# Flamingo block on one core: the second FFN in groups of two row tiles, its steps moved among the engines' queues, and keys awaited by head

## The chip, the cores and the metric

One core of a Trainium2 chip runs the whole program in one launch. The metric is the device time in microseconds, the median of the runs shown. Before the change it is 1502.17 us (three runs, 1498.61 to 1502.75).

## What is computed

x has 2048 rows of 512 (batch 8, 256 rows each), ctx the same shape. Four steps, each with its own gate:

```
x = x + tanh(g_xattn[0]) * wkv(layernorm(x), ctx)               # recurrence along the rows
x = x + tanh(g_ffn[0]) * bit_ffn(layernorm(x), w1, w2)          # 512 -> 2048 -> 512, quantized
x = x + tanh(g_xattn[1]) * attention(layernorm(x), ctx, Wq, Wkv, Wp)
x = x + tanh(g_ffn[1]) * ffn(layernorm(x), w1, w2, w3)

# attention: 16 heads of 32; q, k, v rounded to 127 steps of their largest; all 2048 keys
attn = softmax(q @ k.T);  attn = round(attn / (max(attn) / 255)) * max(attn) / 255;  out = attn @ v @ Wp + bp
# ffn: ternary weights, 512 -> 1408 -> 512
hidden = sigmoid(x @ q(w1).T) * (x @ q(w2).T);  out = hidden @ q(w3).T
```

## The kernel before

There are 16 row tiles of 128 rows (NT). Four stages follow each other with a barrier between: loading, the recurrence with keys and values (to some 240 us), the first FFN with the queries (to 501 us), and attention_and_ffn, which holds the attention, its projection and the second FFN. The change touches the last, and the end of SyncE's program (SP) in the one before.

**The attention runs in slots.** A unit is one head of one row tile; there are UNITS = 256, and slot s begins unit s. Each engine's program is a loop over the same slots, written out; within a slot it does what is due, in the order of the program text, and engines wait for each other by semaphores alone. For unit u: TensorE makes the scores in two halves of 1024 keys (scores, L1408). VectorE scales each half into SS and takes its minimum (evict, L1537). GpSimd makes the bias (L1624), ScalarE the exponential in 8 bits, 0 to 255 (weights, L1724). Two slots later VectorE transposes it in 32-bit words (turn, L1546), SP stores it to e_scratch and loads it back in another order (L1360, L1367). Four slots later GpSimd unpacks it to fp16 (unpack, L1633), six slots later TensorE weighs the values with it (weigh, L1421; the first unit of each tile is weighed one slot later, beside the second).

When the 16 units of a tile are done its outputs are divided, turned, projected with fp32 products (L1433, L1443, L1444, slots 25 to 27 after its first unit) and added to X (gain, L1651, slot 29). Statistics (L1558), the factor and the shift on GpSimd follow at slot 33.

**The FFN goes in groups of four tiles** (GROUP = 4, WINDOW = 64 slots). Each tile's rows are normalized on GpSimd (L1682), turned on TensorE (L1455) and kept as a high fp16 part (ScalarE, L1755) and a low one (VectorE, keep_low_rows, L1574). From slot UP_AT = 88 of a group there are 11 steps j (HC1, one per 128 hidden columns) of four slots: eight gate products and then eight up products, the stationary operand the weights and the moving one 512 columns, the four tiles' rows. Each half slot issues two (up, L1480). ScalarE takes tanh of the gate into HF, the [128, 512] tile VM (L1763, slot 4j+1, behind the exponential). VectorE's hide (L1567) multiplies with up, slot 4j+4. ScalarE copies the high part to fp16 (L1769, slot 4j+3), and GpSimd subtracts for the low part (L1674, slot 4j+4, behind the unpacking). HF and the halves of pG are single: gate j waits for tanh j-1, up j for hide j-1, tanh j for low j-1.

Then down, in two pairs of tiles at slots DOWN_AT = 135 and 143, seven slots each (PAIR = 8 with the one that finishes): the hidden columns stationary, w3's columns moving, 44 products of 512 columns a pair (L1497). VectorE's finish adds the result to X (L1583) and SP stores the tile.

Weights of the FFN come from DRAM through eight places of 128 KB. An up load takes two places and is issued six slots ahead, a down load one and four slots ahead. Each waits until the product that last read its place is done (load_up L1342, load_down L1348, used). SP does all of this in its own slot loop, behind the store and the load of e_scratch. The last slot is SLOTS = 345; up of the fourth group is in slots 280 to 323.

The stage before ends with SP's waits: on the keys (kt_in, 16 loads of 512 KB issued at L794 and L798, the last twelve when the last FFN product is done), on the q_scratch stores (L786, waited for at L806), and on others.

Of the kernel before, what the change touches and what calls it, by code (L numbers as in the profile page):

```python
# [680 lines left out]
def bit_ffn_and_queries(nc, g, w12, w3, Wq, bq, bp, kt_scratch, v_scratch, q_scratch, x_scratch, up_scratch, down_scratch):  # L681
# [15 lines left out]
    with ExitStack() as ctx:  # L697
# [30 lines left out]
        kt_in, wq_in, bq_in, bp_in, bp_blank, x_out = (t.sem(k) for k in ("kt_in", "wq_in", "bq_in", "bp_in", "bp_blank", "x_out"))  # L728
# [26 lines left out]
        def _(sp):  # L755
# [20 lines left out]
            for n in steps:  # L776
# [27 lines left out]
            sp.wait_ge(kt_in, HEADS * 16)  # L804
# [380 lines left out]
GROUP = 4  # L1185
# [19 lines left out]
SLOTS = DOWN_AT + 2 * PAIR + (NT // GROUP - 1) * WINDOW + 2  # L1205
# [11 lines left out]
def attention_and_ffn(nc, g, Wp, q_scratch, x_scratch, e_scratch, up_scratch, down_scratch, out):  # L1217
# [6 lines left out]
    with ExitStack() as ctx:  # L1224
# [14 lines left out]
        HF = g.VM  # L1239
# [3 lines left out]
        XT = g.X[:, KEPT:KEPT + DC, :].rearrange("p s n -> p (s n)").bitcast(F16).rearrange("p (v c n) -> p v c n", v=2, c=DC)  # L1243
# [19 lines left out]
        gated, upped, tanhed, hidden, drawn, final = (  # L1263
            t.sem(k) for k in ("gated", "upped", "tanhed", "hidden", "drawn", "final"))
# [27 lines left out]
        def up_due(s):  # L1292

            grp, r = divmod(s - UP_AT, WINDOW)
            return (grp, r // 4, r % 4) if 0 <= grp < NT // GROUP and r < 4 * HC1 else None

        def down_due(s, half):

            grp, r = divmod(s - DOWN_AT, WINDOW)
            pair, r = divmod(r, PAIR)  # L1300
            if not 0 <= grp < NT // GROUP or pair > 1 or r == PAIR - 1:
                return []
            step, count = 2 * r + half, 2 * HC1
            return [(grp, pair, i // 2, i % 2) for i in range(step * count // STEPS, (step + 1) * count // STEPS)]

        def up_position(grp, j):
            return 4 * HC1 * grp + 2 * j

        def down_position(grp, pair, j):
            return 4 * HC1 * grp + 2 * HC1 + pair * HC1 + j  # L1310

        def loads_on(position):

            return sum(p % (4 * HC1) >= 2 * HC1 or p % 2 == 0 for p in range(position, -1, -PLACES))
# [6 lines left out]
        def used(position):  # L1321

            grp, r = divmod(position, 4 * HC1)
            if r < 2 * HC1:
                return upped, grp * HC1 + r // 2 + 1
            return drawn, 2 * grp * HC1 + r - 2 * HC1 + 1

        @block.sync
        def _(sp):
# [14 lines left out]
            def load_down(grp, pair, j):  # L1344

                position = down_position(grp, pair, j)
# [6 lines left out]
            for s in range(SLOTS):  # L1353
# [21 lines left out]
                for half in range(2):  # L1375
                    for grp, pair, j, i in down_due(s + DOWN_AHEAD, half):
                        if i == 0:
                            load_down(grp, pair, j)
# [4 lines left out]
                for pair in range(2):  # L1383
                    grp = at_slot(s, DOWN_AT + (pair + 1) * PAIR - 1, WINDOW, NT // GROUP)
                    if grp is not None:
                        for i in range(2):
                            q = grp * GROUP + 2 * pair + i
                            sp.wait_ge(final, q + 1)
                            sp.dma_start(out[:, q, :], X[:, q % KEPT, :]).then_inc(stored[q % KEPT], 16)
# [4 lines left out]
        def _(pe):  # L1394
            misc_read = []

            def scores(u, half):
# [62 lines left out]
            def up(grp, j, part, half):  # L1460

                which, c = part // 2, part % 2 * 2 + half
                n = grp * HC1 + j
                if part == 0 and half == 0:
# [404 lines left out]
```

## Time and profile before

| | us |
|---|---|
| median of three runs | 1502.17 |
| the profiled execution, its own time | 1501.82 |
| its span, first to last instruction | 1500.0 |
| first eviction of the attention starts | 504.8 |
| last eviction of the attention ends | 1378.9 |
| mean granted TensorE clock | 0.88 of full |

Busy shares are of the span. The attention stage is two thirds of it, so a share of the whole says little of either; stretches are read below by windows, and single slots by the start times of VectorE's instructions. An instruction's start may fall before the end of the one ahead of it on its engine, as the pipeline overlaps them. Spans on GpSimd are rough.

### The profile page before, as it was taken

To read this page: it belongs to the slowest core of one execution; us is meant where nothing else is said; L and a number is where in the kernel's file an instruction comes from. 1 tells how busy PE (TensorE), PEld (TensorE's weight loads), DVE (VectorE), ACT (ScalarE), POOL (GpSimd) and SP (SyncE) were. 2 spreads that over 40 slices of the span, in tenths; PEclk is the share of its full clock that TensorE was granted. 3 is DMA by queue.
4 is the path that set the end of the run, shared out by engine and by line. 5 is a ranking of instruction groups with operands and counts; after the bars stand their busy time and mean duration, and the time that the engine had idled before them with its cause. 6 is when DMAs were issued, how large, how long until landed. Compare 5 with 4: busy or idle time off the path is not lost.

```text
span 1500.0 us, 24334 instructions
## 1 busy us (share of the span) xinstructions
PE 1167.3 (78%) x8240; PEld 566.4 (38%) x8240; DVE 1233.3 (82%) x2128; ACT 988.8 (66%) x1161; POOL 830.2 (55%) x824
## 2 busy tenths in 40 slices
PE   3878874699995288777878878888878888878896
PEld 1344442355552023233334334444434444433442
DVE  5899997678874399999999999899999899997120
ACT  3959975889993276766666776666776666776130
POOL 5444542011120267777777787777777777777320
PEclk9989996799998556677669999999999999999898
DMA  7745726515547255555555555675565665565322
GB/s 280 264 142 154 230 81 230 178 48 147 148 151 284 92 178 176 177 172 170 170 174 184 181 183 171 191 222 186 188 196 167 197 219 188 188 193 176 101 92 92
DMA packets 282398, 261.01 MB, mean 174 GB/s; under 512 B 59041, under 2 KB 225953, under 8 KB 279458
## 3 DMA queue, kind: packets, MB, share of 16 engines
q1 hardware_dynamic: 270306, 255.13, 53.1%
q10 hardware_dynamic: 11968, 4.33, 1.1%
q8 instruction: 66, 1.08, 0.3%
q14 instruction: 58, 0.48, 0.1%
HBM read 162.80 MB, written 96.60 MB: 173 GB/s over the span
## 4 chain that ended last, share of the span: by engine, by line
POOL 39%; issue 17%; PE 6%; DVE 3%; ACT 0%; DMA 0%; POOLq 0%; SPq 0%; DVEq 0%; ACTq 0%
POOL at_ET L1633 29%; POOL at_nbias L1624 4%; PE at_pG L1497 3%; PE at_pG L1480 2%; POOL at_HT L1674 2%; DVE at_SS L1537 2%; POOL at_ON L1642 1%; DVE at_EW L1546 1%; POOL at_OT L1682 1%; POOL at_rstd L1662 0%; POOL X L1651 0%; DMA at_wp<-in_Wp 0%; POOL at_wp L1618 0%; DVE X L1583 0%; ACT at_E L1724 0%
## 5 line engine op out<-in xcount | busy, mean ns | idle before, releaser
L1724 ACT ACTIVATE at_E<-at_SS,at_nbias 128x2048 uint8<-128x2048 f32 x256 | 512.6, 2002 | 265.5 <-POOL at_nbias L1624 265.2
L1537 DVE TENSOR_SCALAR_CACHE_REDUCE at_SS<-at_pS,NQS 128x1024 f32<-128x1024 f32 x512 | 634.5, 1267 | 47.7 <-PE at_pS L1408 46.2
L1633 POOL CAST at_ET<-at_EP 128x2048 f16<-128x2048 uint8 x256 | 484.0, 1891 | 13.2
L1408 PE MATMUL at_pS<-KT,at_QT 128*128 128x512 bf16 x1024 | 366.2, 445 | 124.1 <-DVE at_SS L1537 94.5
L1421 PEld LDWEIGHTS at_pO<-VI,at_ET 128*128 128x128 f16 x4096 | 170.1, 100 | 266.5 <-POOL at_ET L1633 155.5
L1421 PE MATMUL at_pO<-VI,at_ET 128*128 128x32 f16 x4096 | 184.4, 181 | 75.0 <-POOL at_ET L1633 54.4
L1480 PE MATMUL at_pG<-X 128*128 128x512 f16 x704 | 201.7, 388 | 1.9 <-DVE X L1574 1.9
L1546 DVE STREAM_TRANSPOSE at_EW<-at_E 128x512 uint32<-128x512 uint32 x256 | 180.9, 706 | 9.4 <-ACT at_E L1724 9.4
L1624 POOL TENSOR_SCALAR at_nbias<-at_low 128x1 f32<-128x1 f32 x256 | 74.1, 289 | 206.9 <-DVE at_SS L1537 197.2
L1408 PEld LDWEIGHTS at_pS<-KT,at_QT 128*128 128x128 bf16 x1024 | 71.8, 101 | 211.0 <-DVE at_SS L1537 133.5
L1497 PE MATMUL at_pG<-X,at_HT 128*128 128x512 f16 x352 | 96.2, 407 | 12.8 <-DVE X L1583 8.4
L1480 PEld LDWEIGHTS at_pG<-X 128*128 128x128 f16 x704 | 68.5, 99 | 88.7 <-issue 12.5
L1040 POOL TENSOR_SCALAR fq_moments<-fq_moments 128x1 f32<-128x1 f32 x16 | 3.6, 224 | 167.2 <-DVE fq_moments L1138 167.2
L364 POOL TENSOR_TENSOR KT<-KT,mx_C 128x512 f32<-128x512 f32 x32 | 47.3, 1498 | 61.9 <-ACT KT L427 61.9
L1674 POOL TENSOR_TENSOR at_HT<-VM,at_HT 128x512 f16<-128x512 f32 x44 | 50.9, 1156 | 38.2 <-ACT at_HT L1769 38.2
L1444 PE MATMUL at_pM<-at_wp,at_OT 128*128 128x512 f32 x128 | 69.1, 622 | 0.0
L527 PE MATMUL mx_pV<-mx_wkv,mx_CV 128*128 128x512 f32 x128 | 68.2, 683 | 0.0
L822 PE MATMUL fq_pH<-KT,fq_XT 128*128 128x512 f16 x256 | 61.2, 391 | 7.1 <-ACT KT L964 6.0
L1150 DVE TENSOR_REDUCE fq_small<-KT 128x1 f32<-128x2048 f32 x16 | 36.6, 2286 | 36.6 <-ACT KT L964 36.6
L586 DVE TENSOR_TENSOR_SCAN KT<-mx_decays,KT 128x255 f32<-128x255 f32 x64 | 59.0, 962 | 6.0 <-POOL KT L364 6.0
L842 PE MATMUL fq_pO<-KT 128*128 128x512 f16 x256 | 59.5, 387 | 0.0
L876 PE MATMUL fq_pQ<-fq_wq,fq_XCT 128*128 128x512 f32 x128 | 58.0, 595 | 1.8 <-ACT fq_XCT L980 1.8
(210 smaller groups left out, 1648.7 us busy)
## 6 DMA issues: line engine op xcount, KB each, us to landing
e_scratch<-at_EW SPq DMA_DIRECT2D x256, 256.0 KB, 2.1
at_EP<-e_scratch SPq DMA_DIRECT2D x256, 256.0 KB, 3.0
fq_raw<-in_w SPq DMA_DIRECT2D x24, 704.0 KB, 5.4
VI<-in_w SPq DMA_DIRECT2D x16, 1024.0 KB, 6.2
X<-up_scratch SPq DMA_DIRECT2D x44, 256.0 KB, 3.1
X<-down_scratch SPq DMA_DIRECT2D x88, 128.0 KB, 2.8
kt_scratch<-mx_KTS SPq DMA_DIRECT2D x16, 512.0 KB, 4.5
KT<-kt_scratch SPq DMA_DIRECT2D x16, 512.0 KB, 8.3
```

Source lines behind the costliest of these rows:

```text
L527: ins = nc.tensor.matmul(out[:], rows(c), wkv[:, c, columns:columns + D], start=False, stop=(c == DC - 1))
L1408: ins = nc.tensor.matmul(pS[:, half, 512 * w:512 * w + 512], QT[:, i, :], g.KT[:, head_of(u), lo:lo + 512], start=True, stop=True)
L1421: ins = nc.tensor.matmul(o, ET[:, u % RING, k // 4, k % 4, :], g.VI[:, k, h * HD:(h + 1) * HD], start=(k == 0), stop=(k == NT - 1))
L1444: ins = nc.tensor.matmul(pM[:], OT[:, c, :], wp[:, c, :], start=False, stop=(c == DC - 1))
L1480: ins = nc.tensor.matmul(pG[:, which, :], weights, XT[:, v, c, :], start=(c + v == 0), stop=(c + v == DC))
L1497: ins = nc.tensor.matmul(pG[:, i, :], HT[:, v, j, row:row + P], place(position), start=(j + v == 0), stop=(j + v == HC1))
L1537: nc.vector.tensor_scalar(SS[:, u % RING, half * HALF:(half + 1) * HALF], pS[:, half, :], g.NQS[:, q, h:h + 1], None, ALU.mult, ALU.min, a ...
L1546: nc.vector.transpose(EW[:, u % 2, :], E[:, u % 2, :].bitcast(U32)).then_inc(turned, 1)
L1624: nc.gpsimd.tensor_scalar(nbias[:, h:h + 1], low[:, h, 0:1], low[:, h, 1:2], LN255, ALU.min, ALU.add).then_inc(biased, 1)
L1633: nc.gpsimd.tensor_copy(ET[:, r].rearrange("p g k (a j) -> p g k a j", a=4), EP[:, r].bitcast(U8).rearrange("p (a g j k) -> p g k a j", a= ...
L1674: nc.gpsimd.tensor_tensor(HT[:, 1, j, :], HF[:], HT[:, 0, j, :], ALU.subtract).then_inc(hlow, 1)
L1724: nc.scalar.activation(E[:, u % 2, :], SS[:, u % RING, :], ACT.Exp, bias=nbias[:, h:h + 1], scale=-1.0, accum_out=total[:, q % 2, h:h + 1] ...
```

## The change

- GROUP is 2 and WINDOW 32: eight groups of two tiles. Up takes two slots a step j (gate in the first, up in the second; eight products of 256 columns a slot, four a half), from slot 56 of a group's window. Down is one pair, seven slots from slot 81, with finish at slot 88.
- pG and HF are used by turns, j % 2: bank j % 2 holds gate and up of step j, 256 columns each. Up j waits for hide j-2, tanh j for low j-2. tanh waits for the whole step, gate and up.
- On ScalarE tanh (slot 2j+2) and the high copy (2j+3) stand ahead of the exponential of their slot; hide is in slot 2j+3, low in slot 2j+3 behind the bias and ahead of the unpacking. finish stands ahead of each eviction of its slot.
- Up weights are loaded for each group, so 88 times and not 44; down 88 times as before. A group has 34 positions in the eight places, one of them empty.
- SP no longer waits for the keys. TensorE waits for the first four heads' keys at unit 0, and for the others in threes at units 1, 5, 9 and 13; the loads are issued in that order.

```diff
@@ bit_ffn_and_queries, SP
-                        sp.dma_start(g.KT[:, h, :], kt_scratch[:, h, :]).then_inc(kt_in, 16)
+                        sp.dma_start(g.KT[:, h, :], kt_scratch[:, h, :]).then_inc(g.first_keys_in, 16)
...
-                    for h in range(HEADS // 4, HEADS):
-                        sp.dma_start(g.KT[:, h, :], kt_scratch[:, h, :]).then_inc(kt_in, 16)
+                    for k in range(4):
+                        for h in range(HEADS // 4 + k, HEADS, 4):
+                            sp.dma_start(g.KT[:, h, :], kt_scratch[:, h, :]).then_inc(g.keys_in[k], 16)
...
-            sp.wait_ge(kt_in, HEADS * 16)
@@ constants
-GROUP = 4
+GROUP = 2
-NORMALIZE_AT = (WINDOW + 2, WINDOW + 5 - 16, WINDOW + 14 - 32, WINDOW + 19 - 48)
-X_TURN_AT = (WINDOW + 4, WINDOW + 7 - 16, WINDOW + 16 - 32, WINDOW + 21 - 48)
+NORMALIZE_AT = (WINDOW + 15, WINDOW + 19 - 16)
+X_TURN_AT = (WINDOW + 17, WINDOW + 21 - 16)
 UP_AT = WINDOW + 24
-DOWN_AT = 2 * WINDOW + 7
+DOWN_AT = UP_AT + 2 * HC1 + 3
-SLOTS = DOWN_AT + 2 * PAIR + (NT // GROUP - 1) * WINDOW + 2
+SLOTS = DOWN_AT + PAIR + (NT // GROUP - 1) * WINDOW + 2
+SPAN = 3 * HC1 + 1
@@ tiles
-        HF = g.VM
+        HF = g.VM[:].rearrange("p (a n) -> p a n", a=2)
-        XT = g.X[:, KEPT:KEPT + DC, :]...
+        XT = g.X[:, KEPT:KEPT + DC // 2, :]...
@@ up_due, down_due, positions
-            return (grp, r // 4, r % 4) if 0 <= grp < NT // GROUP and r < 4 * HC1 else None
+            return (grp, r // 2, r % 2) if 0 <= grp < NT // GROUP and r < 2 * HC1 else None
...
-            pair, r = divmod(r, PAIR)
-            if not 0 <= grp < NT // GROUP or pair > 1 or r == PAIR - 1:
+            if not 0 <= grp < NT // GROUP or r >= PAIR - 1:
                 return []
...
-            return 4 * HC1 * grp + 2 * j
+            return SPAN * grp + 2 * j
...
-            return drawn, 2 * grp * HC1 + r - 2 * HC1 + 1
+            return drawn, grp * HC1 + min(r - 2 * HC1, HC1 - 1) + 1
@@ tensor, scores
+                if half == 0 and u == 0:
+                    pe.wait_ge(g.first_keys_in, HEADS // 4 * 16)
+                if half == 0 and u < HEADS and u % 4 == 1:
+                    pe.wait_ge(g.keys_in[u // 4], 48)
@@ tensor, up
-                        if grp:
-                            pe.wait_ge(final, grp * GROUP - 1)
-                    else:
-                        pe.wait_ge(tanhed, n)
-                if part == 2 and half == 0:
-                    if j == 0 and grp:
-                        pe.wait_ge(final, grp * GROUP)
-                    elif j:
-                        pe.wait_ge(hidden, n)
-                weights = place(up_position(grp, j), (2 * c + which) * P, P)
-                for v in range(2):
-                    ins = nc.tensor.matmul(pG[:, which, :], weights, XT[:, v, c, :],
-                                           start=(c + v == 0), stop=(c + v == DC))
-                if c == DC - 1:
-                    ins.then_inc((gated, upped)[which], 1)
+                    if j >= 2:
+                        pe.wait_ge(hidden, n - 1)
+                    elif grp:
+                        pe.wait_ge(final, (grp - 1) * GROUP + j + 1)
+                for c in range(2 * half, 2 * half + 2):
+                    weights = place(up_position(grp, j), (2 * c + which) * P, P)
+                    for v in range(2):
+                        ins = nc.tensor.matmul(pG[:, j % 2, which * GROUP * P:(which + 1) * GROUP * P], weights, XT[:, v, c, :],
+                                               start=(c + v == 0), stop=(c + v == DC))
+                if which and half:
+                    ins.then_inc(upped, 1)
@@ vector
-                dve.wait_ge(upped, n + 1)
                 dve.wait_ge(tanhed, n + 1)
-                nc.vector.scalar_tensor_tensor(out=HF[:], in0=HF[:], scalar=1.0, in1=pG[:, 1, :],
+                nc.vector.scalar_tensor_tensor(out=HF[:, n % 2], in0=HF[:, n % 2], scalar=1.0, in1=pG[:, j % 2, GROUP * P:],
                                                op0=ALU.add, op1=ALU.mult).then_inc(hidden, 1)
...
+                    grp = at_slot(s, DOWN_AT + PAIR - 1, WINDOW, NT // GROUP)
+                    if grp is not None:
+                        finish(grp * GROUP + half)
                     if s < UNITS:
                         evict(s, half)
...
-                        due = up_due(s - 4)
+                        due = up_due(s - 3)
                         if due and due[2] == 0:
                             hide(*due[:2])
@@ gpsimd
             for s in range(SLOTS):
                 if s < UNITS:
                     bias(s)
+                due = up_due(s - 3)
+                if due and due[2] == 0:
+                    keep_low_hidden(*due[:2])
...
-                due = up_due(s - 4)
-                if due and due[2] == 0:
-                    keep_low_hidden(*due[:2])
@@ scalar
-                act.wait_ge(gated, n + 1)
-                if n:
-                    act.wait_ge(hlow, n)
+                act.wait_ge(upped, n + 1)
+                if n >= 2:
+                    act.wait_ge(hlow, n - 1)
...
             for s in range(SLOTS):
+                due = up_due(s - 3)
+                if due and due[2] == 0:
+                    keep_high_hidden(*due[:2])
+                due = up_due(s - 2)
+                if due and due[2] == 0:
+                    tanh(*due[:2])
...
-                due = up_due(s - 1)
-                if due and due[2] == 0:
-                    tanh(*due[:2])
-                due = up_due(s - 3)
-                if due and due[2] == 0:
-                    keep_high_hidden(*due[:2])
```

## Rows read from the trace of the kernel before

**Rows 1.** The page: busy time of the engines, and the costliest group.
```profile
PE 1167.3 (78%) x8240; PEld 566.4 (38%) x8240; DVE 1233.3 (82%) x2128; ACT 988.8 (66%) x1161; POOL 830.2 (55%) x824
...
L1724 ACT ACTIVATE at_E<-at_SS,at_nbias 128x2048 uint8<-128x2048 f32 x256 | 512.6, 2002 | 265.5 <-POOL at_nbias L1624 265.2
```
**Rows 2.** Windows of one tile: evictions' busy time, granted clock, DMA share, GB/s.
```profile
504.80:559.70 54.90, 39.29 (x65) 0.56 0.45 146
559.70:610.10 50.40, 39.65 (x67) 0.70 0.56 176
610.10:661.30 51.20, 39.66 (x67) 0.70 0.55 172
...
820.00:874.60 54.60, 39.76 (x67) 1.00 0.58 182
...
929.10:988.50 59.40, 40.23 (x67) 0.91 0.65 201
```
**Rows 3.** Timeline of single slots, 874 to 892: start, us, engine.
```profile
874.57 1.28 DVE L1537 TENSOR_SCALAR_CACHE_REDUCE at_SS<-at_pS,NQS 128x1024 f32<-128x1024 f32 x1
...
875.11 0.29 POOL L1624 TENSOR_SCALAR at_nbias<-at_low 128x1 f32<-128x1 f32 x1
...
878.18 1.28 DVE L1537 TENSOR_SCALAR_CACHE_REDUCE at_SS<-at_pS,NQS 128x1024 f32<-128x1024 f32 x1
...
881.97 1.28 DVE L1537 TENSOR_SCALAR_CACHE_REDUCE at_SS<-at_pS,NQS 128x1024 f32<-128x1024 f32 x1
...
884.98 1.28 DVE L1537 TENSOR_SCALAR_CACHE_REDUCE at_SS<-at_pS,NQS 128x1024 f32<-128x1024 f32 x1
...
887.99 1.28 DVE L1537 TENSOR_SCALAR_CACHE_REDUCE at_SS<-at_pS,NQS 128x1024 f32<-128x1024 f32 x1
...
891.69 1.28 DVE L1537 TENSOR_SCALAR_CACHE_REDUCE at_SS<-at_pS,NQS 128x1024 f32<-128x1024 f32 x1
```
**Rows 4.** The chain of waits, 1392 to 1500: start, us, what.
```profile
1405.30 0.86 PE at_pM L1444 x2
...
1426.24 35.32 PE at_pG L1480 x160
...
1463.00 1.15 POOL at_HT L1674
...
1467.90 11.36 PE at_pG L1497 x44
...
1480.84 9.67 PE at_pG L1497 x44
```
**Rows 5.** Timeline and windows (PE, PEld, DVE, ACT, POOL, PEclk, DMA, GB/s) of the end.
```profile
1388.34 3.73 POOL L1633 CAST at_ET<-at_EP 128x2048 f16<-128x2048 uint8 x2
...
1378.90:1393.00 14.10, 8.00 (x114) 4.59 (x114) 4.03 (x8) 4.75 (x9) 12.77 (x12) 0.77 0.70 216
1393.00:1426.20 33.20, 28.29 (x114) 13.23 (x114) 5.83 (x10) 3.57 (x7) 6.73 (x9) 0.89 0.30 92
...
1464.25 0.60 ACT L1763 ACTIVATE VM<-at_pG 128x512 f32<-128x512 f32 x1 [1.32 <-POOL at_HT L1674]
```
**Rows 6.** Products of 128 columns, 429 us, and the loads of L1480.
```profile
429.40 0.61 PE L833 MATMUL fq_pHT<-fq_ident,KT 128*128 128x128 f16 x8
...
L1480 PEld LDWEIGHTS at_pG<-X x704: 95/98/152, 791.3 to 1464.6; 128*128 128x128 f16 x176
```
**Rows 7.** Waits of SP, 520 to 1400: total us, times, longest.
```profile
SPq L1348 <- PE at_pG L1497: 11.8, 7, 7.9
```
**Rows 8.** SP at the stage's boundary: its wait, its issues, the windows.
```profile
SPq L806 <- DMA q_scratch<-fq_QT: 6.5, 1, 6.5
...
475.00 19.57 SPq L786 DMA_DIRECT2D q_scratch<-fq_QT  x9
...
475.00:485.00 10.00, 0.40 (x4) 0.23 (x4) 1.44 (x4) 0.59 (x1) 0.00 (x0) 0.68 0.99 391
485.00:495.00 10.00, 0.00 (x0) 0.00 (x0) 0.00 (x0) 0.00 (x0) 0.00 (x0) 0.50 0.26 95
```

More of the change, by code:

```diff
@@ L1262, in attention_and_ffn @@
             t.sem(k) for k in ("powered", "widened", "rooted", "shifted", "xn", "x_turned", "xt"))
-        gated, upped, tanhed, hidden, drawn, final = (
-            t.sem(k) for k in ("gated", "upped", "tanhed", "hidden", "drawn", "final"))
+        upped, tanhed, hidden, drawn, final = (
+            t.sem(k) for k in ("upped", "tanhed", "hidden", "drawn", "final"))
         xhigh, hhigh, hlow = t.sem("xhigh"), t.sem("hhigh"), t.sem("hlow")
@@ L1375, in _ @@
                 for half in range(2):
-                    for grp, pair, j, i in down_due(s + DOWN_AHEAD, half):
+                    for grp, j, i in down_due(s + DOWN_AHEAD, half):
                         if i == 0:
-                            load_down(grp, pair, j)
+                            load_down(grp, j)
                 q = tile_due(s, HEADS + 1)
@@ L1382, in _ @@
                     sp.dma_start(X[:, q % KEPT, :], x_scratch[:, q - KEPT, :]).then_inc(x_in[q % KEPT], 16)
[L1383 to L1389, printed above, removed]
+                grp = at_slot(s, DOWN_AT + PAIR - 1, WINDOW, NT // GROUP)
+                if grp is not None:
+                    for q in range(grp * GROUP, grp * GROUP + GROUP):
+                        sp.wait_ge(final, q + 1)
+                        sp.dma_start(out[:, q, :], X[:, q % KEPT, :]).then_inc(stored[q % KEPT], 16)
             for k in range(KEPT):
@@ L1458, in turn_rows, with up @@
                     misc_read.append((xt, m + 1))
-            def up(grp, j, part, half):
-                which, c = part // 2, part % 2 * 2 + half
+            def up(grp, j, which, half):
                 n = grp * HC1 + j
-                if part == 0 and half == 0:
+                if which == 0 and half == 0:
                     position = up_position(grp, j)
@@ L1490, in down @@
                 if j == 0 and i == 0:
[L1491 to L1495 removed]
+                    pe.wait_ge(hlow, (grp + 1) * HC1)
                 for v in range(2):
[L1497 removed]
+                    ins = nc.tensor.matmul(pG[:, i, :], HT[:, v, j, i * P:(i + 1) * P], place(position),
                                            start=(j + v == 0), stop=(j + v == HC1))
@@ L1508, in _ @@
                         up(*due, half)
-                    for grp, pair, j, i in down_due(s, half):
-                        down(grp, pair, j, i)
+                    for grp, j, i in down_due(s, half):
+                        down(grp, j, i)
                     late = s - LAG
@@ L1598, in _ @@
                             statistics(q)
-                        due = up_due(s - 4)
+                        due = up_due(s - 3)
                         if due and due[2] == 0:
                             hide(*due[:2])
-                    for pair in range(2):
-                        grp = at_slot(s, DOWN_AT + (pair + 1) * PAIR - 1, WINDOW, NT // GROUP)
-                        if grp is not None:
-                            finish(grp * GROUP + 2 * pair + half)
                 m = group_tile_due(s - 1, X_TURN_AT)
```

38 lines of the change are left out of this document (18 added, 20 removed).

## The prediction

> **What bounds the kernel now.** I read the share of busy time first, then the attention stage tile by tile, then single slots, then the end of the chain of waits. VectorE is the busiest engine [rows 1], and the chain over the whole span passes most often through GpSimd's unpacking, which is merely the step that each unit goes through last. Neither tells what a slot of the attention costs. The windows of one tile do [rows 2]: 50.4 to 51.2 us for 16 units without the FFN (3.2 a slot), 54.6 with the products up beside it, 59.4 where both pairs of products down begin and a finish falls in. Single starts on VectorE show what a slot is made of [rows 3]: from one first eviction to the next it is 3.01 us where only the two evictions and the transpose stand (881.97 to 884.98), 3.61 with hide between (874.57 to 878.18), 3.79 with the statistics (878.18 to 881.97). VectorE goes straight from one instruction to the next, so in the loop **whatever is put on VectorE is paid for, and what stands on the other engines is not**, but for the slots with the output projection, where TensorE is late.
>
> The last eviction ends at 1378.9 and the span at 1500.0. **These 121.1 us are an end without attention**, where the FFN of the last four tiles stands nearly alone. Its chain [rows 4] is TensorE: products down of the group before, 35.3 us of products up (to the last tanh at 1464.25 it is 38.0), 11.4 and 9.7 us of down. The change bears on this stage most: the last group becomes two tiles.
>
> **The end, term by term** (from the 121.1 us). The schedule itself says what is left there: the attention is weighed by slot 262. Before, what remains is all of down of tiles 8 to 11 (slots 263 to 277), all of up and down of tiles 12 to 15. After: up of tiles 12 and 13 from slot 262 (4 of 11 columns of HT), their down (273 to 279), up and down of tiles 14 and 15. Up still starts at slot 280.
>
> 1. Draining the units, 1378.9 to 1392.7: five unpackings of 1.89 and what stands between them on GpSimd [rows 5]. One part low of 1.16 becomes two of some 0.65 (between half of 1.16 and all of it; its fixed part is at most the 0.29 of the bias instruction [rows 3]), one normalize of 0.77 moves out. 13.8 becomes 13.2.
> 2. From the last weighing to the end of the projection, 1392.7 to 1409.2, 16.5 us, is stretched by down. The work itself is a copy and the product with the inverse (1.9 with what lies between), four transposes, another copy (1.9), and five fp32 products of some 0.86 each (the chain has them so, with pieces of down between [rows 4]). With three halves of up (0.43 each) between: 1.9 + 1.9 + 4.3 + 1.3 = 9.4.
> 3. From there to up, 17.1 us: gain, statistics, normalize, the turned rows of tiles 14 and 15 with down between. After, GpSimd's gain stands behind the low part of a column that itself waits for ScalarE's copy (about 1 us more), then GpSimd normalizes tile 14, and the 44 products of down (9.5 us) run with the turning. I count 3.9 us to the first down, 11.5 for down and transposes, 0.9 for finish: 16.3.
> 4. Up, 38.0 us: 176 products of 512 columns at 216 ns (38.0 over 176; the chain shows 35.32 us of it [rows 4]). They become 176 of 256. No row has 256 columns. The bounds are 56 ns for 128 columns, each with its own load (8 in 0.61 us, the last taking 0.22, so 0.39 over 7) [rows 6], and 216 for 512; the line between gives 109 ns. So 19.2 (9.9 at the one bound, 38 at the other).
> 5. From the last up to down, 3.7 us (tanh 0.60 [rows 5], low 1.15 [rows 4], hide and high of some 0.65 between): 2.2 at 256 columns, though tanh then waits for both halves of its column. By line through 0.60 at 512 and 2.00 at 2048 a tanh of 256 is 0.36; the others I take at 0.06 plus half.
> 6. Down, 22.6 us (11.4, a finish, 9.7) becomes one of 11.3, as the first starts at half clock (the same 44 products go in 11.36 and in 9.67 [rows 4]).
> 7. Finish, the store and the end, 9.5 us from the end of the last down at 1490.5 (1480.84 and 9.67 [rows 4]): unchanged.
>
> Sum 13.2 + 9.4 + 16.3 + 19.2 + 2.2 + 11.3 + 9.5 = 81.1, plus 2 us as TensorE will have idled before step 2 and 3, as it did before 1394 (granted clock 0.89 in 1393 to 1426, and 0.77 before it, a mean of stretches at 1.2 and at 2.4 GHz [rows 5]). 83.1 against 121.1: **38 us less**.
>
> **The loop.** Hide goes from 0.60 each 4 slots to one of 256 columns each 2. The reciprocal of 16 elements shows what one more instruction costs here: it takes 0.21 by itself, but a slot that holds it and a hide is 3.70 (887.99 to 891.69 [rows 3]), 0.09 over one with hide alone, of which 0.02 are the elements; 0.60 for 512 is then 0.53 of columns and 0.07 fixed, so 0.33 for 256 (between 0.30 and 0.60). 88 of 0.33 against 44 of 0.60 is 2.6 us more over all, part of it in the end. Finish (16) and the low part of rows (16) stay as they are. The FFN starts at slot 56 and not at 88, which moves work from the end into two tiles of the loop. Down moves from slots 7 to 13 and 15 to 21 of a tile to 1 to 7, and so leaves the projection at 9 to 11. A tile with up keeps its 54.5; a tile with down I put at 51.2 + 3 x 0.33 hide + 1.2 two finishes + 1.2 two low parts + 0.9 projection beside up + 1.1 at slot 7, where down meets two weighings = 56.6. Six pairs of these are 666, the four tiles ahead 54.9 + 50.4 + 51.2 as now [rows 2] + 53.8 (51.2, three hides, two low parts, and 0.4 beside the projection) = 210.3. Together 876.3 from the first eviction's start to the last one's end, against 1378.9 - 504.8 = 874.1: 2 us more.
>
> Moves that I cost at little, and their cover. Tanh and high (0.36 each) now stand ahead of the exponential: ScalarE waits there for the bias anyway, 265 us in all [rows 1], and high's own wait for hide ends 1.2 us before the second eviction does. Low ahead of the unpacking delays it 0.65 us every second slot: GpSimd then has 0.29 + 0.65 + 1.89 = 2.83 of a slot of 3.01. Without this cover the bias, and so the exponential and the transpose two slots on, would be late. TensorE has, in a slot with up, 0.86 of scores (four of 216 ns), 0.87 of up and some 0.4 of weighing. Up weights are read 88 times and not 44: 11.5 MB more over some 700 us, 16 GB/s beside 182 at a DMA share of 0.58 [rows 2], hidden.
>
> **On SP one wait is longer.** The first load of the next group's up weights is issued at slot 82 of a window, but its place is free only when the sixth column of down is drawn, in slot 84; the next, at slot 84, waits for slot 86. Stores and loads of E queue behind. I count the store 3 us late, landing just as the transpose asks for it, the unpacking 2 us late, and weighing with it. I take 0.2 us a window of seven for it, 1 us; if nothing absorbs it it is 4.5 us each: what the two waits hold back, 3.1 and 1.4. SP's waits of this kind were short before [rows 7].
>
> **Keys awaited by head.** SP no longer holds the end of the second stage for the keys. But it then waited for the q_scratch stores, not for the keys: its last wait there is 6.5 us on q_scratch, whose nine last issues take from 475.0 to 494.6, behind the keys in the same queue [rows 8], and the first eviction stands at 504.8. The queue moves 391 GB/s up to 485, the keys, and 95 from there, the q stores. So nothing, 0 (at best 1 us, if the new order of heads lets a q store land earlier; at worst 1).
>
> Span: 1500.0 - 38 + 3 = **1465**. The profiled execution took 1501.8, 1.8 more than its span, and lies 0.4 under the median of 1502.2. So 1467.
>
> **Rivals.** (a) *The queue of SP gives it back.* The store behind the wait comes later than counted and the transpose waits: 7 windows of 3 to 4.5 us, 21 to 31 us. 1488 to 1497. For: the wait is sure, by the order of loads. Against: two slots of slack between exponential and transpose. 0.15. (b) *TensorE becomes the bound*, the one that ends slower. If a load of weights is not hidden behind a product of 256 columns, a pair costs 98 + 109 = 207 ns and up takes as long as before. The last up gives nothing (19 us lost, 4 more for tiles 12 and 13), and in the loop a slot with up has 3.0 us of TensorE; the three projection slots of both tiles pay 0.86 each, 34 us over 6.6 windows. 1467 + 57 = 1524. It decides from 174 ns a pair on, where it eats the 35 us. Against: 128 columns at 56 ns although a load is 98 ns busy [rows 6]. 0.04. The Trainium skill ("TensorE: Matmul & The Clock Gate", under the mechanism of packing) says weight loads overlap products in flight only when their row groups differ, which is what this rival supposes; the trace disagrees, as full-width pairs go at 56 ns. The same page's back-to-back gap gives 262 cycles for 256 columns, an estimate of 109 ns by it, and the sum would stay. (c) *The loop gains*: the tile with down costs 55 us as no projection lies beside it, and the queue costs nothing: 1455. 0.16. (d) *The last up is paced by tanh, hide, copy and low*, one after the other (step 5) as now, where each is released 3.5 us after the last (38.0 over 11): then 2.2 to 2.3 us a column and not 1.75, 1473. Against: HF and pG are now double. 0.05.
>
> Forecast case 0.60. A measurement of this kernel tells about 0.3%, 4.5 us, from no change. Range 1450 to 1490: the upper half of (a) and (b) lie outside, with what else I may have missed. Faster by over 0.3%: all but (b) and the worst hundredth of (a), 0.95; within 0.01; slower 0.04.
>
> **What would show it.** The profile after: from last eviction to end 83 us; 176 products up of 256 columns 108 to 110 ns apart at full clock; last down 11 us once; loop from the first eviction's start to the last one's end 876; slots with hide 3.34; SP's wait for a place 3 us at slot 82; the first eviction still at 505. I would be wrong if slots 84 to 88 of each window were over 4 us (a), if pairs were over 150 ns (b), or if TensorE idled between up columns of the last group (d).

## The result, and the profile after

The kernel after takes 1480.85 us (median of four, 1477.87 to 1488.33), the one before beside it 1501.76 (four, 1498.61 to 1502.75): 21 us less. The ratio on record is 0.9883 with a 95% interval of 0.9862 to 0.9904; the quotient of the two medians is 0.9861. Either way the change is faster and clear of noise, by 1.2 to 1.4%, where 2.3% were forecast. The profiled execution of after took 1478.97 us, its span is 1477.2. The forecast was 1467 for the time and 1465 for the span.

| us | before | forecast | after |
|---|---|---|---|
| first eviction starts | 504.8 | 505 | 502.5 |
| first eviction's start to last one's end | 874.1 | 877.3 | 891.0 |
| from there to the end of the span | 121.1 | 83.1 | 83.6 |
| span | 1500.0 | 1465 | 1477.2 |

So the end is as forecast, and **the loop is 13.7 us longer than forecast**. The busy times of the whole span, which stood in [rows 1] for before, hardly tell of it: TensorE and VectorE were busy about as long as before, and the loads of weights, 627.0 us for 566.4, are the only large difference.

```profile
PE 1156.4 (78%) x8944; PEld 627.0 (42%) x8944; DVE 1233.1 (83%) x2172; ACT 993.8 (67%) x1249; POOL 834.0 (56%) x868
```

Windows of after: the loop (the window ends 0.3 us short of the last eviction's end, 1393.54), then an even tile (128 to 143, products up beside it) and the odd tile behind it (144 to 159, products down), each with the evictions' busy time, the granted clock, the DMA share and GB/s, as in [rows 2]:

```profile
502.50:1393.20 890.70, 637.13 (x1023) 0.88 0.62 195
...
939.20:993.70 54.50, 39.79 (x65) 0.96 0.61 189
993.70:1054.60 60.90, 40.06 (x67) 0.90 0.65 206
```

The tile with up takes the 54.5 us of the forecast. The tile with down takes 60.9; the six of them (the last with what follows its last slot) take 355.0 against a forecast of 6 x 56.6 = 339.6. From one first eviction to the next, the slots of tile 144 to 159 last, by the starts of VectorE's evictions,

```
144-151   3.01 6.22 3.61 3.00 3.08 4.18 4.43 5.35
152-159   3.67 3.01 4.59 4.03 3.01 3.34 3.01 3.34
```

The slots with hide (157, 159) have their 3.34. Two places stand out: slot 145 (the first of down, slot 81 of a group) and slots 149 to 151 (85 to 87).

**Slot 145.** All engines in windows of after (PE, PEld, DVE, ACT, POOL busy, PEclk, DMA share, GB/s), from the last slots with up to slot 145:

```profile
979.20:989.20 10.00, 8.07 (x91) 4.75 (x88) 9.40 (x17) 7.04 (x9) 6.52 (x8) 1.00 0.59 182
989.20:993.70 4.50, 2.50 (x21) 0.89 (x20) 4.50 (x8) 2.66 (x4) 4.34 (x4) 0.50 0.67 211
993.70:996.70 3.00, 2.64 (x22) 1.16 (x22) 3.00 (x6) 2.81 (x5) 2.73 (x5) 0.50 0.77 228
996.70:999.70 3.00, 2.35 (x15) 1.09 (x14) 2.73 (x8) 1.47 (x1) 2.85 (x3) 0.50 0.82 253
999.70:1002.90 3.20, 3.20 (x17) 1.56 (x16) 1.27 (x2) 1.43 (x4) 2.14 (x4) 0.51 0.78 228
```

and the timeline of after in slot 145:

```profile
998.58 1.06 PE L1412 MATMUL at_pS<-KT,at_QT 128*128 128x512 bf16 x2
...
999.43 1.91 PE L1492 MATMUL at_pG<-X,at_HT 128*128 128x512 f16 x4
...
999.68 1.28 DVE L1532 TENSOR_SCALAR_CACHE_REDUCE at_SS<-at_pS,NQS 128x1024 f32<-128x1024 f32 x1 [0.23 <-PE at_pS L1412]
...
1001.86 1.06 PE L1412 MATMUL at_pS<-KT,at_QT 128*128 128x512 bf16 x2
...
1002.96 1.28 DVE L1532 TENSOR_SCALAR_CACHE_REDUCE at_SS<-at_pS,NQS 128x1024 f32<-128x1024 f32 x1 [1.99 <-PE at_pS L1412]
```

Between the last product up (slot 141) and the first one down (slot 145) are three slots in which TensorE has scores and weighing only. The granted clock is 1.00 (2.4 GHz) up to 989.2, in the first of these slots, and 0.50 (1.2 GHz) for 13.7 us from there. That costs nothing in the slots with little on TensorE. But it lasts into slot 145, where down, two weighings and the turned rows meet: four products of down take 1.91 us, TensorE is busy for all of 3.20 us, and VectorE waits 1.99 for scores. Slot 145 then takes 6.22, where at full clock it takes 4.03 (below). It is long in five of the six tiles: 5.81, 5.55, 6.22, 6.21, 6.20, and 4.00 in the last, 9.8 us over 4.03 in all.

**Slots 149 to 151.** SP's issues and what hangs on them in after's timeline, then SP's waits over the loop, as in [rows 7]:

```profile
1005.32 0.38 SPq L1369 DMA_DIRECT2D at_EP<-e_scratch  x1
...
1010.78 0.32 SPq L1344 DMA_DIRECT2D X<-up_scratch  x1
...
1012.17 0.38 SPq L1362 DMA_DIRECT2D e_scratch<-at_EW  x1
1012.64 0.38 SPq L1369 DMA_DIRECT2D at_EP<-e_scratch  x1
...
1015.03 0.71 DVE L1541 STREAM_TRANSPOSE at_EW<-at_E 128x512 uint32<-128x512 uint32 x1 [1.09 <-DMA e_scratch<-at_EW]
...
1017.43 1.89 POOL L1626 CAST at_ET<-at_EP 128x2048 f16<-128x2048 uint8 x1 [4.31 <-DMA at_EP<-e_scratch]
...
1019.73 2.00 ACT L1717 ACTIVATE at_E<-at_SS,at_nbias 128x2048 uint8<-128x2048 f32 x1 [4.01 <-POOL at_nbias L1617]
```

```profile
SPq L1344 <- PE at_pG L1492: 30.8, 7, 5.1
SPq L1361 <- DMA at_EP<-e_scratch: 21.9, 29, 2.2
SPq L1369 <- DMA e_scratch<-at_EW: 21.4, 25, 1.9
```

SP issues nothing from 1005.70 to 1010.78: it waits 5.1 us for the place of the next group's first up weights, which the sixth column of down still reads. The store of E, which has nothing to do with them and whose transpose was done at 1008.48, goes out behind it at 1012.17. Read on down the timeline: the transpose waits 1.09 for the store, the unpacking 4.31 for the load, and as the bias stands behind the unpacking on GpSimd, the exponential 4.01 for the bias. The two slots of slack are used up. Each of the six windows in the loop has one such wait of 5.07 us; the seventh in the row's count is one of 0.41 at 1356.0. The seventh window's wait lies behind the loop, from 1420.90 to 1429.89, and is the 9.0 of this row (SP's waits from 1393 on):

```profile
SPq L1344 <- PE at_pG L1492: 12.5, 4, 9.0
```

**The end.** Windows of after, columns as above, from the last eviction on: the drain, projection and down, the last up with its tail, the last down with the store:

```profile
1393.20:1407.00 13.80, 8.56 (x129) 6.26 (x130) 3.84 (x10) 5.19 (x11) 13.28 (x14) 0.88 0.63 202
1407.00:1436.80 29.80, 25.46 (x148) 14.40 (x145) 5.29 (x11) 6.55 (x15) 8.43 (x13) 0.94 0.28 82
1436.80:1458.30 21.50, 19.35 (x176) 17.09 (x176) 5.12 (x12) 8.66 (x22) 7.35 (x11) 1.00 0.61 175
1458.30:1477.20 18.90, 9.66 (x44) 4.22 (x44) 1.41 (x2) 0.00 (x0) 0.00 (x0) 0.82 0.16 51
```

The chain of waits of after, where [rows 4] had 35.32 us of products up and two runs of products down, and the line of the products up in this stretch (shortest, median, longest ns):

```profile
1422.28 0.65 PE at_pG L1492 x2
...
1429.91 0.32 SPq L1344
1430.27 2.67 DMA X<-down_scratch
1432.99 2.87 PE at_pG L1492 x12
1435.88 0.76 DVE X L1577
...
1436.78 17.64 PE at_pG L1479 x160
...
1458.35 9.67 PE at_pG L1492 x44
```

```profile
L1479 PE MATMUL at_pG<-X x176: 269/273/273, 1436.8 to 1455.9; 128*128 128x256 f16 x176
```

The 273 ns are the length of one product, of which several overlap, not their pace: 176 products between 1436.8 and 1455.9 are 19.1 us over 175 gaps, 109 ns each.

### The profile page after: what moved, and what is told of

It is laid out like the page before. It is cut to its first block, busy times and chain, and to the rows that moved or that the text cites. A ratio compares the mean times of both kernels' runs of the same rounds, so it can differ in the third digit from the quotient of the medians.

```text
span 1477.2 us, 26013 instructions
## 1 busy us (share of the span) xinstructions
PE 1156.4 (78%) x8944; PEld 627.0 (42%) x8944; DVE 1233.1 (83%) x2172; ACT 993.8 (67%) x1249; POOL 834.0 (56%) x868
## 4 chain that ended last, share of the span: by engine, by line
POOL 20%; issue 15%; PE 14%; DVE 12%; DMA 3%; ACT 1%; SPq 0%; POOLq 0%; DVEq 0%; ACTq 0%
POOL at_ET L1626 15%; DVE at_SS L1532 8%; PE at_pM L1448 3%; DVE at_EW L1541 3%; PE at_pS L1412 3%; PE at_pG L1479 3%; PE at_pG L1492 2%; POOL at_nbias L1617 2%; DMA at_EP<-e_scratch 2%; PE at_pO L1425 1%; POOL at_HT L1667 1%; PE at_pM L1447 1%; DMA e_scratch<-at_EW 1%; POOL at_ON L1635 1%; POOL at_OT L1675 0%
## 5 line engine op out<-in xcount | busy, mean ns | idle before, releaser
L1412 PE MATMUL at_pS<-KT,at_QT 128*128 128x512 bf16 x1024 | 357.8, 436 | 84.5 <-DVE at_SS L1532 56.5
L1479 PE MATMUL at_pG<-X 128*128 128x256 f16 x1408 | 205.1, 275 | 16.0 <-DVE VM L1561 13.4
L1479 PEld LDWEIGHTS at_pG<-X 128*128 128x128 f16 x1408 | 134.6, 98 | 105.8 <-issue 38.6
L1492 PE MATMUL at_pG<-X,at_HT 128*128 128x512 f16 x352 | 102.5, 416 | 5.4 <-POOL at_HT L1667 4.4
L1667 POOL TENSOR_TENSOR at_HT<-VM,at_HT 128x256 f16<-128x256 f32 x88 | 59.1, 672 | 42.9 <-ACT at_HT L1762 38.9
L823 PE MATMUL fq_pH<-KT,fq_XT 128*128 128x512 f16 x256 | 61.6, 393 | 6.5 <-ACT KT L965 5.4
L1561 DVE SCALAR_TENSOR_TENSOR VM<-VM,at_pG 128x256 f32<-128x256 f32 x88 | 34.4, 391 | 34.9 <-ACT VM L1756 34.9
```

Of the source, the lines that this page charges most:

```text
L1412: ins = nc.tensor.matmul(pS[:, half, 512 * w:512 * w + 512], QT[:, i, :], g.KT[:, head_of(u), lo:lo + 512], start=True, stop=True)
L1479: ins = nc.tensor.matmul(pG[:, j % 2, which * GROUP * P:(which + 1) * GROUP * P], weights, XT[:, v, c, :], start=(c + v == 0), stop=(c + v ...
L1492: ins = nc.tensor.matmul(pG[:, i, :], HT[:, v, j, i * P:(i + 1) * P], place(position), start=(j + v == 0), stop=(j + v == HC1))
L1667: nc.gpsimd.tensor_tensor(HT[:, 1, j, :], HF[:, n % 2], HT[:, 0, j, :], ALU.subtract).then_inc(hlow, 1)
```

## The experiments

The theory after the result: the loop lost to two separate things, SP's queue in slots 85 to 87 and the clock in slot 81, and the moves ahead of the exponential cost nothing as they stand. The rivals: that slots 81 and 85 to 87 are one loss (late work in 81 running on), that the moves are the loss, and that the loop was simply costed too low. All kernels start from the one after but for the last, which starts from before. The first four ran beside a before of 1500.38 us (seven runs), the last four beside one of 1497.46 (17 runs); a comparison between the two sets goes by ratio to before. As the ratio on record and the quotient of medians differ by up to 0.2% (for after), smaller differences are read from loops and slots alone.

| kernel | us, median (runs) | ratio to before, 95% | loop, us |
|---|---|---|---|
| after | 1480.85 (4) | 0.9883, 0.9862 to 0.9904 | 891.0 |
| load later | 1465.96 (4) | 0.9759, 0.9736 to 0.9783 | 875.4 |
| fill the gap | 1477.48 (4) | 0.9841, 0.9827 to 0.9856 | 886.3 |
| turn in the gap | 1478.59 (4) | 0.9859, 0.9840 to 0.9877 | 889.4 |
| load later and fill | 1455.66 (4) | 0.9701, 0.9687 to 0.9716 | 866.7 |
| the same, tanh behind | 1545.66 (4) | 1.0316, 1.0294 to 1.0339 | 954.4 |
| the same, high behind | 1580.92 (4) | 1.0557, 1.0535 to 1.0579 | 991.4 |
| the same, low behind | 1461.98 (4) | 0.9761, 0.9741 to 0.9781 | 873.6 |
| before, keys edit alone | 1498.11 (12) | 1.0006, 0.9993 to 1.0020 | |

The loop is that of the profiled execution, first eviction's start to last one's end. Read beside it the start itself: it lay at 500.9, 503.5, 501.3 and 507.0 in the first four, and these have the same program ahead of it as after (502.5). So up to some 6 us of a single execution's time can be chance at that boundary, and the mechanisms are read from loops and slots.

**Load later.**

```diff
-LOAD_AHEAD = 6
+LOAD_AHEAD = 4
```

> The changed kernel with the up weights issued four slots ahead and not six, so that SP reaches the wait for a place when the place is (nearly) free. Theory (SP's queue holds back the store and load of E in slots 85 to 88 of each window): SP's waits on the products of down fall from 30.8 us to under 5, those on stores and loads of E from 43 to under 10, the slots 84 to 87 of a window with down lose 1.5 to 4 us each, the loop loses about 12 us of 890.7, the run comes to 1468 (1465 to 1473); the end stays at 84 us. Rival (the long slots come from TensorE at 1.2 GHz after three slots without FFN): the slot with the first down keeps its 5.6 to 6.2 us, slots 85 to 88 keep over half of what they have too much, the run stays over 1475.

Measured 1465.96, and the loop is 875.4, 15.6 us shorter. SP's waits over the loop:

```profile
SPq L1369 <- DMA e_scratch<-at_EW: 12.7, 14, 1.8
SPq L1361 <- DMA at_EP<-e_scratch: 8.4, 14, 1.2
SPq L1350 <- PE at_pG L1492: 3.8, 3, 1.6
```

The 30.8 us of waits for a place are down to 3.8 (now of down weights), and slots 85 to 87, which came to 76.9 us over the six tiles of after, are 3.00, 3.61 and 3.66 in each of them, 61.6 in all. These 15.3 us are, net, the gain of the loop. SP's waits on stores and loads of E fell to 12.7 and 8.4, where under 10 in all was expected, and the end, expected to stay at 84, went from 83.6 to 81.0. So the queue's cost is shown, and with it that the two losses are not one: slot 81 is still 6.20 to 6.25 in three of the tiles. There a stretch at half clock covers the slot; in the other three the clock is back at 1.00 by 0.8 us into it at the latest, and slot 81 takes 4.01 or 4.02. So the price of the clock in this slot, 2.2 us, shows here with no work added. Slot 177 (81 of its group, at half clock) and slot 145 (at full clock but for its first 0.8 us) in windows of this kernel:

```profile
1100.90:1107.10 6.20, 5.33 (x30) 2.60 (x30) 3.98 (x9) 2.91 (x4) 4.99 (x6) 0.52 0.85 257
990.00:994.00 4.00, 3.29 (x31) 1.79 (x31) 3.84 (x10) 2.52 (x3) 3.30 (x4) 0.89 0.92 277
```

The 3.3 us that slot 81 lost in all are offset by slots 73 and 74 of two tiles, together 1.5 us longer in each, also beside a stretch at half clock.

**Fill the gap.** TensorE gets two more products of 512 columns in each half of the three slots between up and down. They write to a free half of pG that nobody reads; nothing is left out.

```diff
+            def fill(grp):
+                pe.wait_ge(hidden, grp * HC1 + 10)
+                pe.wait_ge(hhigh, grp * HC1 + 2)
+                for _ in range(2):
+                    nc.tensor.matmul(pG[:, 1, :], HT[:, 0, 0, 0:P], HT[:, 0, 0:2, :].rearrange("p j n -> p (j n)"), start=True, stop=True)
...
+                    grp, r = divmod(s - UP_AT, WINDOW)
+                    if s < UNITS and grp >= 0 and 2 * HC1 <= r < 2 * HC1 + 3:
+                        fill(grp)
```

> The changed kernel with products that nobody reads in the three slots between up and down (two of 512 columns in each half slot, 12 a window; they add work and leave none out). Theory (TensorE's clock falls to its lower level there, and down begins at half speed beside the turned rows): granted clock stays at full in those slots, the slot with the first down falls from 5.6 to 6.2 us to about 4.2, six windows give 10 to 12 us, run 1470. Rival (SP's queue alone): slot 81 of a window stays as it is or the added work makes it longer, the run is 1481 or more. With SP's queue as it is, slots 85 to 88 keep their excess in both.

Windows of this kernel in the same tile, the last 10 us before its start, its first slot, and slot 145:

```profile
981.90:991.90 10.00, 7.08 (x69) 3.54 (x66) 10.00 (x20) 6.99 (x8) 8.13 (x8) 1.00 0.71 228
991.90:994.90 3.00, 2.30 (x24) 1.09 (x24) 3.00 (x8) 2.77 (x5) 2.73 (x5) 1.00 0.73 227
994.90:998.90 4.00, 2.80 (x28) 1.79 (x30) 3.83 (x9) 2.50 (x3) 3.31 (x4) 1.00 0.81 247
```

The clock stays at 1.00 through the gap, and slot 81 is 4.02 or 4.03 in all six tiles: the 9.8 us are gone from it. But the loop gained only 4.7, where 10 to 12 were expected. Slots 85 to 87 now come to 81.7 us instead of 76.9, half of the gain given back. SP's wait for the place is the same 5.07 us in each window; why these slots are longer is not shown, the 4.8 us are measured. The Trainium skill ("TensorE: Matmul & The Clock Gate", Part 1, What's actually happening) has it that the gated state is the default one and that activity lifts it; the trace agrees, 0.50 without and 1.00 with products that nobody needs.

**Turn in the gap.** The same by useful work: the normalizing and the turned rows of a group's first tile two slots earlier.

```diff
-NORMALIZE_AT = (WINDOW + 15, WINDOW + 19 - 16)
-X_TURN_AT = (WINDOW + 17, WINDOW + 21 - 16)
+NORMALIZE_AT = (WINDOW + 13, WINDOW + 19 - 16)
+X_TURN_AT = (WINDOW + 15, WINDOW + 21 - 16)
```

> The changed kernel with the even tile's rows normalized at slot 77 and turned at slot 79 of a window, in the gap, and not at 79 and 81, beside the first down. By the clock theory the eight transposes do not keep the clock up for certain, but slot 81 loses their 0.6 us (1.2 at half clock) and the wait of ScalarE with them: slot 81 from 6 to about 5 us or below, 6 us over six windows, run 1475. If it is the load of TensorE at slot 81 that counts and the clock stays up as well: 1470. If neither (SP's queue alone): 1481.

Inconclusive as a remedy. Slot 81 falls to 3.80, but what goes with it on VectorE moves into slots 79 and 80 (4.24 and 3.61 for 3.34 and 3.01), and the clock still falls in the gap, now for 6.8 us. The loop is 1.7 us shorter, where 6 were expected, and the ratio's interval overlaps that of after.

**Load later and fill.** Both edits.

> Both the later loads and the filled gap. If the two causes are separate and make up the loop's excess over my forecast (14.4 us) and more, the gains add: loop 868 to 872, run 1458 to 1462. If they share one cause, it gives no more than the better of the two alone.

The fastest kernel of the study, 1455.66, below the expected 1458 to 1462. Windows of its loop (evictions alone, up to 0.4 us before its end), and with all engines its tile 144 to 159 and slot 145:

```profile
507.00:1373.30 866.30, 638.34 (x1023) 0.93 0.64 200
```

```profile
990.10:1045.00 54.90, 46.19 (x448) 26.79 (x456) 52.75 (x91) 37.74 (x44) 41.30 (x43) 1.00 0.73 228
993.10:997.10 4.00, 2.81 (x28) 1.79 (x30) 3.83 (x10) 2.50 (x3) 3.31 (x4) 1.00 0.82 245
```

The loop is 24.4 us shorter than after's. That is more than the two gains taken apart (15.6 and 4.7), and nearly what the slots of after had shown (15.3 and 9.8, together 25.1). No stretch at half clock is left in it from the first FFN slot to the last unit, and each tile with down takes 55.0 us. What it costs: TensorE is 46.19 us of 54.90 busy, still no bound.

**Tanh behind the exponential**, on top of this kernel. The tanh of slot 2j+2 stands behind the exponential, the scaling of outputs and the copies of its slot.

```diff
-                due = up_due(s - 2)
-                if due and due[2] == 0:
-                    tanh(*due[:2])
...
                 if m is not None:
                     keep_turned_rows(m)
+                due = up_due(s - 2)
+                if due and due[2] == 0:
+                    tanh(*due[:2])
```

> The kernel with later loads and filled gap (1455.7 us), with tanh alone put back behind the exponential of its slot. Theory (tanh must stand ahead once a column takes two slots): the exponential of slot s ends 2.5 us into slot s+1, tanh 0.36 later, at 2.9, and VectorE asks for it at 1.9: each of some 77 hides in the loop waits 1 us, run about 1525 (1500 to 1545). Rival (the order on ScalarE is free, since it waits for the bias 240 us anyway): 1453 to 1460.

1545.66, 88 us more in the loop. Timeline around one hide:

```profile
999.74 0.38 ACT L1767 ACTIVATE VM<-at_pG 128x256 f32<-128x256 f32 x1
1000.16 0.42 DVE L1572 SCALAR_TENSOR_TENSOR VM<-VM,at_pG 128x256 f32<-128x256 f32 x1 [2.45 <-ACT VM L1767]
```

VectorE stands for 2.45 us ahead of hide, until tanh is done. The wait differs from slot to slot, from under 0.2 to 3.2 us, 90.0 in all over the loop; of the 68 slots with hide 13 stay at 4.0, and the others take 4.3 to 6.7, mostly in place of 3.34. A tile with up takes 64.5 for 54.5, one with down mostly 58.7 for 55.0. The mechanism was expected, its size was larger: 88 us in the loop, where 1525 meant some 70, and 1545.66 lies just above the expected range.

**High part behind the exponential**, in the same way.

```diff
-                due = up_due(s - 3)
-                if due and due[2] == 0:
-                    keep_high_hidden(*due[:2])
...
                 if m is not None:
                     keep_turned_rows(m)
+                due = up_due(s - 3)
+                if due and due[2] == 0:
+                    keep_high_hidden(*due[:2])
```

> The same kernel with the high copy alone put back behind the exponential, while the low part on GpSimd stays ahead of the unpacking. Theory: GpSimd's low waits for that copy, 2.9 us into the next slot, the unpacking and the next bias behind it; two slots then last 0.29 + 2.2 + 0.4 + 0.67 + 1.89 + 0.29 + 1.89 and gaps, 8.0 us for 6.35: run about 1580 (1550 to 1610). Rival (absorbed by the slack between units): under 1465.

1580.92, as expected. Two of its waits between 520 and 1490, over the loop:

```profile
PE at_pO L1425 <- POOL at_ET L1637: 176.3, 93, 4.1
...
POOL at_HT L1678 <- ACT at_HT L1773: 166.7, 65, 2.9
```

GpSimd's low part waits for the copy, the unpacking stands behind it, and weighing waits for the unpacking: GpSimd, busy for 53% of this span, passes its wait on, since its program is worked off in order.

**Low part behind the unpacking**, to see what its place ahead of it is worth.

```diff
-                due = up_due(s - 3)
-                if due and due[2] == 0:
-                    keep_low_hidden(*due[:2])
...
                 if q is not None:
                     gain(q)
+                due = up_due(s - 3)
+                if due and due[2] == 0:
+                    keep_low_hidden(*due[:2])
```

> The same kernel with the low part alone put back behind the unpacking (and behind gain) in its slot. I expect nothing: GpSimd's work in a slot is the same 2.85 us and the low part is asked for two columns later; the unpacking comes 0.67 us sooner; only the last column's low part, at slot 79 of a window, comes 1.9 us later before down, 0 to 0.5 us a window. Run 1453 to 1460. Rival (the place behind the bias is worth something of its own): over 1465.

Slower than the kernel it starts from, by 0.6% of the ratio to before and by 6.9 us in the loop, and just above the expected 1453 to 1460. Timeline in slot 81:

```profile
772.01 0.67 POOL L1678 TENSOR_TENSOR at_HT<-VM,at_HT 128x256 f16<-128x256 f32 x1
772.82 0.92 PE L1500 MATMUL at_pG<-X,at_HT 128*128 128x512 f16 x2 [1.93 <-POOL at_HT L1678]
```

TensorE waits 1.93 us for the last low part of the group, with its scores behind that wait, and the clock falls just then (at 773.0). Slot 81 takes 5.97 to 5.99 in the three tiles where it does and 4.38 or 4.39 in the others, for 4.03. That makes 6.9 us over the six tiles; every other slot from 56 on agrees to 0.22. So the place ahead of the unpacking costs nothing and gives down its last column in time. The expectation had named this delay and priced it at 0 to 0.5 us a window; it was 0.35 to 1.96.

**Keys alone**, on the kernel before: the waits by head, in the new order of loads, without the rest.

```diff
-                        sp.dma_start(g.KT[:, h, :], kt_scratch[:, h, :]).then_inc(kt_in, 16)
+                        sp.dma_start(g.KT[:, h, :], kt_scratch[:, h, :]).then_inc(g.first_keys_in, 16)
...
-            sp.wait_ge(kt_in, HEADS * 16)
...
+                if half == 0 and u < HEADS and u % 4 == 1:
+                    pe.wait_ge(g.keys_in[u // 4], 48)
```

> The kernel before with the edit to the keys alone: awaited by head on TensorE, issued in that order, no wait on SP. Theory (the end of that stage waits for the q_scratch stores): no difference, 1500 (1498.5 to 1502), and SP still waits some 6.5 us for q_scratch. Rival (the 2.3 us by which the changed kernel's attention starts earlier come from it, and 1.2 in its third slot): 1497, below 1498 in the median.

No difference, 1.0006 (0.9993 to 1.0020); the 1498.11 stand beside a before of 1497.46 in the same set, so this is no gain over it. The third slot of the attention took 9.38 us here and 10.92 in before's profiled execution, but the same slot ranges from 9.38 to 10.78 over the kernels that have this edit, and the medians show no gain. SP's wait at the boundary, between 440 and 520, is what it was in [rows 8]:

```profile
SPq L807 <- DMA q_scratch<-fq_QT: 6.5, 1, 6.5
```

## Why the prediction came out as it did

The time was inside the range, 14 us above the forecast, and not in the case that was named likeliest: it lies between that and rival (a). Point by point:

- **The end** (83.1 forecast, 83.6 measured). Term 4, the largest: 176 products of 256 columns 109 ns apart, 19.1 us, exactly the line between the bounds. Term 1: 13.5 for 13.2. Terms 2 and 3 with their 2 us for the clock: 29.8 for 27.7, and of this 3.1 are, by the chain, TensorE waiting for a load of down weights, issued at 1430.27 behind SP's wait of 9.0 us, which the forecast had counted at nothing there; with the loads later the end is 2.7 shorter. Before had a wait of this kind too, the 7.9 in [rows 7], which lies behind its loop (1388.88 to 1396.74) and which the prediction passed over when it called these waits short. Term 5: 2.4 (1455.9 to 1458.3) for 2.2. Term 7: 9.2 for 9.5. Term 6: 9.67 for 11.3, as down began at full clock this time; in the kernel with both remedies it began at half and took 11.36. Which clock a single run of products meets is worth 1.7 us here.
- **Slots with hide and tiles with up**: 3.34 and 54.5, as forecast.
- **The step that failed is SP's queue.** It was costed at 0.2 us a window, with 4.5 as its bound. In the six windows of the loop it took 15.3 us, 2.55 each, and 3.1 behind the loop. The place, the wait and what stands behind it were right, and so was rival (a) as a mechanism (its own price was 3 to 4.5); of its sign, slots 84 to 88 over 4 us each, slots 85 to 87 show it with a mean of 4.27, 84 and 88 with 3.08 and 3.66 do not. The first wait of a window is 5.07 us where the forecast had 3.1; the second, put at 1.4, came once, with 0.41. Wrong above all was the argument for the small value, that the two slots between exponential and transpose absorb it: they absorb 2.5 of 5.07 and not all but 0.2. Behind the one wait the store and then the load go out late, and each waits for the other's landing besides (21.4 and 21.9 us in after, 12.7 and 8.4 with the loads later).
- **A loss without a term**: the clock in slot 81, 9.8 us. The prediction gave the end 2 us for an idle TensorE, but did not look for idle stretches that the new schedule makes in the loop. They could be read off it: up ends at slot 77, down starts at 81.
- **A gain without a term**: a tile with down is worth 55.0 us and not 56.6, in the kernel where nothing disturbs it: 329.9 us and not 339.6 over the six tiles, 9.7 less. This was the part of rival (c) on the loop, and its 1455 is what the kernel with both remedies takes.
- These add up: 14.3 (queue, 15.3 less the 1.0 forecast) + 9.8 (clock) - 9.7 (tiles with down) - 1.4 (first four tiles, 208.9 for 210.3) = 13.0, and the loop is 13.7 over the forecast. Of the other 0.7, 0.6 are rounding in the forecast, where six pairs of 111.1 are 666.6 and stand as 666. The loss and the gain without a term cancel, so it is by luck that the total is off by no more than the queue.
- **Keys at nothing**: right, shown by itself. The 2.3 us by which after began earlier are within the scatter of that start.
- **Moves at nothing because covered**: as placed they cost nothing, with slots with hide at 3.34 and tiles with up at 54.5 as forecast. Moved back, tanh costs 88 us of loop and the high copy 125, and the low part 6.9.
- **Rival (b)**, loads of weights not hidden: out. 109 ns a pair in which a load is busy 98. The rule of the Trainium skill ("TensorE: Matmul & The Clock Gate", Part 3, The mechanism), that a load overlaps products in flight only where their row groups differ, does not hold for these full-width pairs. The same section also lets a load into the background weight buffer be pulled ahead of products in flight, which would fit what the trace shows. The same page's Back-to-back issue gap has 262 cycles for 256 columns, an estimate of 109 ns at 2.4 GHz, and the trace agrees. **Rival (d)**: out, up columns of the last group are paced by TensorE, busy for 19.35 of the stretch's 21.50 us, the rest being the 2.4 behind the last product.

Open: why fill alone makes slots 85 to 87 longer by 4.8 us was not tried by itself; why tanh behind costs a quarter more than worked out, 88 for some 70; and whether useful work could fill the gap, as only one way of placing it ran.

## What to carry to other kernels

A load that is issued early into a place that is not yet free is not what costs; its wait stands in a program that is worked off in order, so look at what is issued behind it, add up the slack of that chain and issue the load no earlier than its place falls free. When a schedule is squeezed, read off which slots are left with little on TensorE just ahead of a full one: the clock lost there is paid in the full slot. And two such losses are to be removed together before either remedy is judged, since filling the gap gave 4.7 us of loop alone and 8.8 as the second step.

## What was not expected of the hardware

- The clock fell within three slots without the FFN: TensorE, busy 8.07 of 10.00 us before and then 2.50 of 4.50, was granted 0.50 for 13.7 us. With four more products of 512 columns a slot it stayed at 1.00, and the kernel that does more work (1472.0 us of span, of after 1477.2) ends sooner.
- The same gap of the same schedule gave 13.7 us at half clock at 989.2, 1105.2 and 1217.9, 6.8 at 880.0 and 1333.9, and 10.2 at 763.9: what the clock costs differs from tile to tile.
- The first eviction started anywhere between 500.9 and 507.0 in five kernels that are the same up to there, 6.1 us or 0.4% of the whole time; a difference of 0.3% between two single executions can be this alone.
